# A dense idle matmul behind each of three one-row bias matmuls, in a transformer block on eight cores

## The chip, the cores and the metric

The kernel runs on the eight NeuronCores of one Trainium2 chip, two dies of four cores each. Every core runs the same program on its own 256 of the 2048 rows of the sequence, and no core waits for another. The metric is the device time of the slowest core in microseconds (us). Line numbers (L1640) are those of the kernel before the change.

## What is computed

The reference is a chain of four residual layers on x of 2048 x 128 in float32, with 16 heads of 8:

```python
x = x + attn_a(layernorm(x))   # full attention over 2048 positions, with rotary embedding
x = x + ffn(layernorm(x))      # a mix of each row with the row before it, a gate and a squared relu
x = x + attn_b(layernorm(x))   # "second attention": each position attends over its own 16 heads
x = x + ffn(layernorm(x))
```

In this order of axes, the second attention makes scores of 16 x 16 per position. Its projection is `qkv = x @ W_qkv + b_qkv`, and the bias is not zero.

## The kernel before

Each core keeps two tiles of 128 own rows (`QT` = 2), and one "halo" row, the last of the core before it, which the mixing in the second ffn layer needs. The first attention fills the time up to about 125 us. The tail behind it goes layer by layer, each a chain of small steps that pass from TensorE to ScalarE and VectorE and back.

All engines run a list of instructions in the order of the source. On TensorE, at the edit, that order is:

- the last matmuls of the first ffn layer: keys, gates and values (`keys_of`, `gates_of`, `values_of`, L1617 to L1626), and the value product of the halo row (L1649);
- three bias matmuls (`qkv_bias`, L1640). A bias is added to a projection by a matmul whose stationary operand is one row of ones (`ones_row`, one partition of the array's 128) and whose moving operand is one row of the bias. Two write 128 x 256 (query and key for each tile), one writes 16 x 384 (the halo row). They start the accumulation of the PSUM banks that the projections finish;
- a fourth bias matmul for the values of both tiles (L1657). It waits for `x_new`, as VectorE reads its bank for the ffn layer until then;
- `stay_warm(2, 0, 2)`: a wait for the variances and then two idle matmuls (`keep_warm`, L1573), whose results nothing reads;
- the transposes of the normalized rows xn (`turn_own`, L1568), which need VectorE's L1101, and two idle matmuls;
- the projections of query and key (L1664) and of the values (L1667), the transpose (L1597) and the projection (L1673) of the halo row;
- the sums of the score products over the 8 elements of a head, as matmuls with the identity (L1680), which VectorE feeds with products (L1167, L1168) and folded halves (L1219, and L635 on GpSimd).

An idle matmul is this, and it goes to PSUM bank 7, which no other work uses while these run:

```python
for _ in range(n):
    pe.matmul(bank(7), kst[0:ALL_ROWS, 1, 0:P], kst[0:ALL_ROWS, 1, 0:CHUNK], start=True, stop=True)
```

It has 114 rows, 128 columns of weights and 512 moving columns in bf16. A float32 matmul shows as two instructions in the trace.

Of the kernel before, what the change touches and what calls it, by code (L numbers as in the profile page):

```python
# [45 lines left out]
WARM_UP, WARM_TURN, WARM_KEYS, WARM_MAX = 14, 2, 2, 2  # L46
WARM = (5, (1, 3), (0, 2), (3, 3))
WARM_COPY = 2
HALO = 2
HR = H * HALO  # L50
SLOTS = 3
# [22 lines left out]

C_IDENT, C_QMASK, C_BLOCK, C_SEL, C_EXCH = 0, P, P + HR, 2 * P + HR, 2 * P + HR + HALO
N_CONST = C_EXCH + HALO

OWN0 = 1 + HALO

ROWS_TURNED = {"attn": 0, 1: QT, 2: 2 * QT, "ctx": 3 * QT, 3: 4 * QT}  # L80
ROWS_BANK, QK_BANK, V_BANK, SCORE_BANK, SUM_BANK, CTX_BANK = (0, 1), (2, 3), 4, (6, 7), (0, 1), (6, 7)
PROJ_BANK, KEY_BANK, GATE_BANK, VAL_BANK = (2, 3), (2, 3), (0, 1), (4, 6)
HALO_ROWS = {1: HALO, 2: 1, 3: 1}
HALO_BANK = {1: 5, 2: 6, 3: 5}
# [78 lines left out]
def build(nc, x_in, xh_in, table_in, w_early_in, w_late_in, cols_in, const_in, dmask_in, ones_in, sel_in, out):  # L163
    with ExitStack() as ctx:
        def sb(name, shape, dt=F32):
            return ctx.enter_context(nc.sbuf_tensor(name, shape, dt))
# [50 lines left out]
        attn = sb("attn", [P, QT, P])  # L217
        attnT = sb("attnT", [P, HALO + OWN])

# [119 lines left out]
        def bank(n, a=0, b=CHUNK):  # L339
            return psum[:, n, a:b]  # L340
# [4 lines left out]
        def late(n, m=1):  # L345
            return w_late[:, n:n + m, :].rearrange("p k n -> p (k n)")
# [913 lines left out]
        def _(pe):  # L1260
# [309 lines left out]
            def keep_warm(n):  # L1570

                for _ in range(n):
                    pe.matmul(bank(7), kst[0:ALL_ROWS, 1, 0:P], kst[0:ALL_ROWS, 1, 0:CHUNK], start=True, stop=True)  # L1573
# [12 lines left out]
            def turn_own(layer):  # L1586
                for t in range(QT):
                    pe.wait_ge(xn2_ready, QT * (layer - 1) + t + 1)
                    turn_rows(xn2, ROWS_BANK, t)
# [21 lines left out]
            def keys_of(f, t):  # L1611
                a, b = (t * P + (HALO if t > 0 or f > 0 else 0), HALO + (t + 1) * P)
                pe.wait_ge(xT_ready, QT * 2 * f + t + 1)
                if (f, t) == (1, 0):
                    pe.wait_ge(xTh_ready, 3)
                to = bank(KEY_BANK[t], 0, b - a)
                pe.matmul(to, w_mu[:, 2, :], xT[:, 1 + a:1 + b], start=True, stop=False)  # L1617
                pe.matmul(to, w_mu[:, 3, :], xT[:, a:b], start=False, stop=True).then_inc(key_ready, 1)
# [16 lines left out]
            turn_own(1)  # L1635
            keep_warm(WARM_COPY)

            def qkv_bias(to, ones, at, n):

                pe.matmul(to, ones, late(BQKV_ROW, 3)[0:1, at:at + n], start=True, stop=False)  # L1640
# [10 lines left out]
            ones_row = v32[0:1, 0:P // H, :, HD]  # L1651
            for t in range(QT):
                qkv_bias(bank(QK_BANK[t], 0, 2 * P), ones_row, 0, 2 * P)
            pe.wait_ge(gateh_ready, 1)
            qkv_bias(psum[0:H, 5, 0:QKV], v32[0:1, 0, :, HD], 0, QKV)
            pe.wait_ge(x_new, 2 * QT - 1)
            pe.matmul(bank(V_BANK, 0, QT * P).rearrange("p (t n) -> p t n", t=QT), ones_row,  # L1657
                      late(BQKV_ROW + 2)[0:1].unsqueeze(1).to_broadcast([1, QT, P]), start=True, stop=False)
            stay_warm(2, *WARM[2])
            turn_own(2)  # L1660
            keep_warm(WARM_COPY)
            for t in range(QT):
# [62 lines left out]
            turn_own(3)  # L1725
            keep_warm(WARM_COPY)
            keys_of(1, 0)
# [117 lines left out]
```

## Time and profile before

| | |
|---|---|
| Time, median of 3 runs | 167.74 us (167.5 to 168.01) |
| Profiled execution, its own time | 167.33 us |
| Span of its slowest core (core 6) | 165.4 us |
| Spans of all cores | 164.0 to 165.4 us |
| TensorE busy | 149.7 us, 90% of the span |
| VectorE busy | 127.9 us, 77% |
| ScalarE busy | 112.7 us, 68% |
| GpSimd busy | 83.3 us, 50% |
| Chain that ended last, by engine | TensorE 60%, VectorE 20%, ScalarE 14% |

A span goes from a core's first instruction to its last, and the time is some 1.9 us longer than the slowest span. The granted clock is the share of 2.4 GHz at which TensorE was allowed to run. In the rows, PE is TensorE, PEld its weight loads, DVE VectorE, ACT ScalarE, POOL GpSimd. Busy time of a matmul holds the end of its pipeline, so that consecutive ones overlap.

### The profile page before, as it was taken

What the parts mean: (1) busy time and instruction counts of PE and PEld (TensorE: products, weight loads), DVE (VectorE), ACT (ScalarE), POOL (GpSimd) and SP (SyncE); (2) the same over time, 40 slices, a digit from 0 to 9 for tenths busy, and PEclk for the clock granted to TensorE, in tenths of its full rate; (3) what the DMA queues carried; (4) which work ended last, traced back from release to release, by engine and by line L of the source; (5) the groups of instructions that cost most, each with busy time, mean ns of one, the idle gap of its engine ahead of it and who ended that gap; (6) DMA issues with size and microseconds to landing.
All of it is one profiled execution on the core that took longest, in us unless ns stands there. A gap on an engine that the chain in (4) does not pass through costs nothing.

```text
span 165.4 us, 3639 instructions; the slowest of 8 cores (164.0 to 165.4 us)
## 1 busy us (share of the span) xinstructions
PE 149.7 (90%) x1310; PEld 70.7 (43%) x1313; DVE 127.9 (77%) x253; ACT 112.7 (68%) x229; POOL 83.3 (50%) x169
## 2 busy tenths in 40 slices
PE   7999899887889999998998999988898999999883
PEld 2347464422313333434333333322334747578652
DVE  2789979886889999899999999980005683889764
ACT  3398676369916979798797998989957652515252
POOL 8947759763347775486759854322000002556200
PEclk9999999999999999999999999999999985899999
DMA  5891015555334232331322200000000000000001
GB/s 115 226 273 36 2 48 141 80 74 60 59 57 52 36 38 41 52 42 17 43 24 28 21 4 6 4 0 3 4 0 0 0 4 0 2 0 0 0 0 38
DMA packets 9963, 6.75 MB, mean 41 GB/s; under 512 B 6858, under 2 KB 8028, under 8 KB 9940
## 3 DMA queue, kind: packets, MB, share of 16 engines
q1 hardware_dynamic: 7480, 5.10, 14.4%
q0 software_dynamic: 2464, 1.40, 8.1%
q8 instruction: 11, 0.18, 0.5%
q14 instruction: 8, 0.07, 0.1%
HBM read 3.38 MB, written 0.33 MB: 22 GB/s over the span
## 4 chain that ended last, share of the span: by engine, by line
PE 60%; DVE 20%; ACT 14%; issue 5%; DVEq 0%
DVE mpart L1020 14%; PE psum L1516 11%; PE psum L1459 8%; PE psum L1498 7%; ACT probs L782 7%; PE psum L1265 5%; PE psum L1680 3%; PE psum L1686 3%; PE psum L1321 3%; PE psum L1573 2%; ACT probs L704 2%; PE psum L1347 2%; PE psum L1301 2%; PE psum L1302 2%; PE psum L1640 1%
## 5 line engine op out<-in xcount | busy, mean ns | idle before, releaser
L782 ACT ACTIVATE probs<-psum 128x512 f32<-128x512 f32 x128 | 69.6, 596 | 14.8 <-PE psum L1498 12.1
L1020 DVE TENSOR_REDUCE mpart<-psum 128x1 f32<-128x1024 f32 x64 | 74.9, 1219 | 5.0 <-PE psum L1459 4.9
L1516 PE MATMUL psum<-probs,v 128*32 128x256 f32 x512 | 40.0, 390 | 1.1 <-ACT acc_sb L790 1.1
L1459 PE MATMUL psum<-kst,qst 50*128 50x512 bf16 x128 | 25.0, 387 | 1.9 <-DVE mpart L1020 1.2
L402 POOL DMA_DIRECT2D kst<-k_parts x42 | 23.8, 578 | 0.3 <-POOL k_parts L497 0.3
L1498 PE MATMUL psum<-qst,kst 50*128 50x256 bf16 x224 | 21.8, 270 | 1.5 <-ACT probs L782 1.0
L527 POOL DMA_DIRECT2D qst<-nmax_row x28 | 16.3, 585 | 4.1 <-POOL nmax_row L524 4.1
L1459 PEld LDWEIGHTS psum<-kst,qst 50*128 50x128 bf16 x128 | 6.2, 93 | 27.3 <-issue 16.2
L1516 PEld LDWEIGHTS psum<-probs,v 128*32 128x32 f32 x512 | 10.8, 108 | 14.1 <-issue 9.4
L522 POOL CAST nmax_row<-nmax 128x2 bf16<-128x2 f32 x14 | 2.6, 184 | 24.3 <-DVE nmax L1027 24.3
L1265 PE MATMUL psum<-acc_sb 128*128 128x512 bf16 x35 | 11.8, 450 | 2.7 <-DVE acc_sb L955 1.2
L1498 PEld LDWEIGHTS psum<-qst,kst 50*128 50x128 bf16 x224 | 8.5, 93 | 10.7 <-ACT probs L782 6.4
L1035 DVE TENSOR_REDUCE o_sum<-psum 128x36 f32<-128x72 f32 x8 | 1.8, 229 | 13.3 <-PE psum L1525 13.3
L653 ACT ACT_TABLE_LOAD x8 | 10.3, 1283 | 0.8 <-PEq L1839 0.7
L576 POOL TENSOR_TENSOR xa<-xa,w_late 128x256 f32<-128x256 f32 x1 | 0.7, 722 | 17.8 <-DVE xnh L1082 17.8
L1573 PE MATMUL psum<-kst 114*128 114x512 bf16 x23 | 7.4, 423 | 0.4 <-DVE mv L1091 0.4
L1265 PEld LDWEIGHTS psum<-acc_sb 128*128 128x128 bf16 x38 | 3.1, 110 | 8.3 <-issue 5.6
L1686 PE MATMUL psum<-probs,const 128*128 128x128 f32 x52 | 6.3, 279 | 0.3 <-DVE probs L1184 0.3
L476 POOL TENSOR_SCALAR probs<-x,rstd,shift 128x128 f32<-128x128 f32 x11 | 5.0, 467 | 3.2 <-DVE shift L896 3.1
L1686 PEld LDWEIGHTS psum<-probs,const 128*128 128x128 f32 x52 | 6.0, 192 | 0.9 <-DVE probs L1184 0.5
L537 POOL TENSOR_TENSOR attn<-o_sum,o_rden 128x32 f32<-128x32 f32 x7 | 1.7, 249 | 8.3 <-DVE o_rden L1037 8.3
L881 DVE BATCH_NORM_STATS2 stats<-x 128x6 f32<-128x128 f32 x16 | 3.4, 276 | 2.9 <-DMA x<-in_x 2.9
(215 smaller groups left out, 226.0 us busy)
## 6 DMA issues: line engine op xcount, KB each, us to landing
x<-in_x SPq DMA_DIRECT2D x4, 256.0 KB, 5.1
w_late<-in_w_late SPq DMA_DIRECT2D x1, 832.0 KB, 6.2
kst<-k_parts SPq DMA_DIRECT2D x14, 48.0 KB
kst<-k_parts POOLq DMA_DIRECT2D x14, 48.0 KB, 2.7
kst<-k_parts SPq DMA_DIRECT2D x14, 32.0 KB
kst<-k_parts POOLq DMA_DIRECT2D x14, 32.0 KB, 2.7
qst<-nmax_row POOLq DMA_DIRECT2D x28, 0.5 KB, 2.0
qst<-nmax_row SPq DMA_DIRECT2D x28, 0.5 KB, 2.0
```

The source lines that it names most:

```text
L402: queue.dma_start(kst[a + first:a + first + n * HD, h, :], k_parts[h * HD:(h + 1) * HD, part, half].rearrange("r n t -> r (n t)").unsqueez ...
L476: last = pool.tensor_scalar(xn[:, n, :], x[:, n, :], rstd[:, n:n + 1], shift[:, n:n + 1], ALU.mult, ALU.add)
L527: pool.dma_start(*row_write(h, 0, k)).then_inc(rows_landed[0][h % 2], 16)
L653: act.activation(warm[:, n:n + 1], eps[:], func)
L782: act.activation(probs[:, (h // 2) % 2, h % 2, KT_ITEM * g:KT_ITEM * (g + 1), :].rearrange("p t n -> p (t n)"), bank(n % SLOTS), ACT.Exp, ...
L1020: dve.tensor_reduce(mpart[:, h % 2, qt, n:n + 1], max_banks(use), AX_X, ALU.max).then_inc(max_taken, 1)
L1265: pe.matmul(to, warm_rows[:, 0:to.shape[0]], warm_rows[:], start=True, stop=True)
L1459: last = pe.matmul(max_banks(use)[:, half * CHUNK:(half + 1) * CHUNK], qst[a:b, h, own], kst[a:b, h, n * CHUNK:(n + 1) * CHUNK], start=Tru ...
L1498: last = pe.matmul(bank((first + half) % SLOTS)[:, k * OWN:(k + 1) * OWN], kst[a:b, h, t * P:(t + 1) * P], qmx[a:b, h, :] if h < FIRST_ROW ...
L1516: last = pe.matmul(acc_strips(pair)[STRIP * s:STRIP * (s + 1), :], v32[:, t, 2 * pair + e, :], probs[:, pair % 2, e, t, :], start=(it == 0 ...
L1573: pe.matmul(bank(7), kst[0:ALL_ROWS, 1, 0:P], kst[0:ALL_ROWS, 1, 0:CHUNK], start=True, stop=True)
L1686: last = pe.matmul(bank(SUM_BANK[t], 0, P), ident, prod[:, 2 + t, g * P:(g + 1) * P], start=(g == 0), stop=(end and g == slices[-1]))
```

## The change

One more constant, and one idle matmul behind each call of `qkv_bias`, three in all. The second and the third bias matmul follow the idle one of the bias before them; the third idle matmul stands in front of the wait for `x_new` and the value bias.

```diff
 WARM_COPY = 2
+WARM_BIAS = 1
 HALO = 2
...
             for t in range(QT):
                 qkv_bias(bank(QK_BANK[t], 0, 2 * P), ones_row, 0, 2 * P)
+                keep_warm(WARM_BIAS)
             pe.wait_ge(gateh_ready, 1)
             qkv_bias(psum[0:H, 5, 0:QKV], v32[0:1, 0, :, HD], 0, QKV)
+            keep_warm(WARM_BIAS)
             pe.wait_ge(x_new, 2 * QT - 1)
```

## Rows read from the trace of the kernel before

**Rows 1.** The page, busy tenths and granted clock in 40 equal slices of the span.

```profile
PE   7999899887889999998998999988898999999883
...
PEclk9999999999999999999999999999999985899999
```

**Rows 2.** Span and mean granted clock of four of the cores.

```profile
core 0: 164.1 us, clock 0.990
...
core 2: 165.3 us, clock 0.978
core 3: 165.1 us, clock 0.990
...
core 6: 165.4 us, clock 0.979
```

**Rows 3.** Chain of waits of core 6 in time: start, us, engine, line.

```profile
133.13 1.94 PE psum L1640 x6
135.07 1.15 PE psum L1657 x2
136.22 0.96 PE psum L1573 x2
...
142.50 5.63 PE psum L1680 x24
```

**Rows 4.** Timeline of VectorE, core 6: start, us, engine, line, operation.

```profile
135.59 0.35 DVE L1101 TENSOR_SCALAR xn<-xa,mv,rstd 128x128 f32<-128x128 f32 x1
```

**Rows 5.** Stretches, core 6: length, then busy time by engine, then granted clock.

```profile
133.00:135.00 2.00, 2.00 (x9) 1.09 (x7) 1.66 (x9) 1.57 (x4) 0.00 (x0) 1.00 0.00 0
135.00:137.00 2.00, 2.00 (x6) 0.88 (x6) 1.22 (x6) 0.00 (x0) 0.00 (x0) 0.50 0.00 0
...
141.00:143.00 2.00, 1.65 (x7) 0.78 (x7) 2.00 (x2) 1.72 (x4) 0.91 (x1) 0.79 0.00 0
```

**Rows 6.** The same view of core 3.

```profile
135.00:137.00 2.00, 2.00 (x6) 0.87 (x5) 1.76 (x8) 0.20 (x2) 0.00 (x0) 0.83 0.00 0
...
139.00:141.00 2.00, 1.71 (x9) 1.29 (x7) 1.15 (x2) 0.78 (x3) 1.12 (x2) 0.82 0.00 0
```

**Rows 7.** The same view of core 0.

```profile
137.00:139.00 2.00, 2.00 (x7) 1.69 (x7) 1.19 (x3) 0.71 (x4) 0.96 (x2) 0.57 0.00 0
```

**Rows 8.** Timeline of TensorE, core 6: start, us, engine, line, operation, count.

```profile
128.27 0.82 PE L1573 MATMUL psum<-kst 114*128 114x512 bf16 x3
...
135.00 1.22 PE L1657 MATMUL psum<-w_late,v 1*128 1x256 f32 x2
...
138.26 1.91 PE L1664 MATMUL psum<-w_late,xT 128*128 128x256 f32 x4
...
142.43 5.68 PE L1680 MATMUL psum<-probs,const 128*128 128x256 f32 x24
```

**Rows 9.** The same view of core 0.

```profile
135.18 0.81 PE L1657 MATMUL psum<-w_late,v 1*128 1x256 f32 x2
135.92 0.60 PE L1573 MATMUL psum<-kst 114*128 114x512 bf16 x2
...
137.02 1.80 PE L1664 MATMUL psum<-w_late,xT 128*128 128x256 f32 x4
```

**Rows 10.** The same view of core 3.

```profile
135.61 0.81 PE L1657 MATMUL psum<-w_late,v 1*128 1x256 f32 x2
...
138.46 1.66 PE L1664 MATMUL psum<-w_late,xT 128*128 128x256 f32 x4
...
146.65 1.13 PE L1680 MATMUL psum<-probs,const 128*128 128x256 f32 x4 [0.18 <-DVE probs L1219]
```

**Rows 11.** The same view of core 2.

```profile
136.21 0.81 PE L1657 MATMUL psum<-w_late,v 1*128 1x256 f32 x2
...
138.47 1.91 PE L1664 MATMUL psum<-w_late,xT 128*128 128x256 f32 x4
```

**Rows 12.** Timeline of VectorE, core 3, first product of the scores.

```profile
139.85 1.22 DVE L1167 TENSOR_TENSOR probs<-kf,psum 128x1024 f32<-128x1024 f32 x1 [0.98 <-ACT kf L848]
```

## The prediction

> **What bounds the kernel now.** I read the page's slices first. TensorE is busy in nine tenths of nearly every slice, and its granted clock is whole everywhere except in slices 33 to 35, 132 to 145 us (8, 5, 8 tenths), where it drops although the engine stays busy [rows 1]. That is the place of the edit. The spans of the cores come next: 164.1 to 165.4 us, and the slowest core sets the time [rows 2]. Then the chain of waits of the slowest core, from 133 us: the one-row bias matmuls of line 1640 (1.94 us), that of line 1657 (1.15), two idle matmuls of line 1573 (0.96) and so on to the score sums of line 1680 at 142.50, with almost only TensorE in it [rows 3]. So here nothing hides an instruction added to TensorE. VectorE confirms it: the second half of xn is written at 135.59 + 0.35 = 135.94 [rows 4], and the chain is still in bias matmuls until 136.22 [rows 3].
>
> Then the clock, core by core, which is what the edit plays for. Core 6 has clock 1.00 until 135.0, 0.50 at once after it, and by the mean of 0.79 over 141 to 143 gets it back 0.84 us into that stretch, at 141.84: 6.8 us at half speed [rows 5]. Core 3 has a mean of 0.83 over 135 to 137, so it falls at 136.32, and 0.82 over 139 to 141, so it is whole again at 139.72: 3.4 us [rows 6]. Core 0 has 0.57 over 137 to 139, so it falls at 137.28 [rows 7]. The fall always comes behind or inside the run of one-row matmuls, at a moment that differs by core by over 2 us. TensorE is 2.00 us busy of 2.00 in front of core 6's fall. The levels are 2.4 and 1.2 GHz.
>
> **The change, part by part.** It adds three idle matmuls of 512 bf16 columns, one behind each bias matmul of line 1640. It removes and moves nothing, and adds no wait and no DMA.
>
> Their price at full clock: three such matmuls took 0.82 us [rows 8] and two took 0.60 [rows 9] (each figure holds the same pipeline end), so one is 0.82 - 0.60 = 0.22 us, and three are 0.65. At half clock two took 0.96 in the chain [rows 3], some 0.45 each, 1.3 for three. Nothing in the trace shows a dense matmul between two one-row ones. It can be cheaper: the six pieces of line 1640 take 1.94 us, where pieces of 256 columns stream in 5.68 / 24 = 0.24 at most [rows 8], so 4 x 0.24 + 2 x 0.36 = 1.7; at least 0.2 of the stretch is weight loading that an insert could cover, and with 0.22 a piece it is 0.4. It can be dearer: behind the last bias of core 0 the next matmul starts 0.74 us after two pieces that stream in 0.43 [rows 9], so a switch may lose 0.1, and there are six. Bounds: 0.25 to 1.25 at full clock. I take 0.65, because the rows of idle matmuls between dense ones are the nearest in kind.
>
> What this moves. From the start of line 1657 to the first projection (line 1664) is 137.02 - 135.18 = 1.84 us on core 0, all at full clock [rows 9], and 138.26 - 135.00 = 3.26 on core 6, all at half [rows 8]: a factor of 1.77. Core 3 needed 138.46 - 135.61 = 2.85, a mixture [rows 10]. With the inserts its line 1657 starts at 136.26, and its fall at 136.32 would then put the whole piece at half speed: 136.26 + 3.2 = 139.5, against 138.46. So the 0.65 becomes 1.05, since work that ran before the fall now runs behind it. Core 2: 138.47 - 136.21 = 2.26 [rows 11], of which by the same factor (3.26 - 2.26) / 0.77 = 1.3 us was at full clock; 0.65 of that is left, the rest of 1.19 takes 2.1, together 2.75, and the first projection comes at 139.6, 1.15 later.
>
> From there to the end there are two routes. By VectorE: the first product (line 1167) starts 139.85 - 138.46 = 1.39 behind the first projection on core 3 [rows 10, 12], the last score sum, released by VectorE, ends at 146.65 + 1.13 = 147.78, 7.93 behind that product, and the span ends 17.3 later (165.1) [rows 2, 10]. By TensorE: on core 6, wholly at half speed, the sums start 142.43 - 138.26 = 4.17 behind the first projection and take 5.68, to 148.11, and again 17.3 to 165.4 [rows 2, 8]. Neither has slack, so a later first projection goes into the end in full.
>
> Does the clock come back as early? In core 6's first 3.4 us at half speed (135.0 to 138.4) the engine finished line 1657, four idle matmuls, two transposes and 0.15 us of projections, and stayed at half; in core 3's (136.3 to 139.7) there were 1.26 us of projections, and it rose [rows 8, 10]. With its first projection at 139.5, core 3 looks like core 6: I expect a second such stretch on cores with an early fall. Then the TensorE route holds: 139.5 + 4.17 + 5.68 + 17.3 = 166.65; without it 139.5 + 1.39 + 7.93 + 17.3 = 166.1. Core 2 by its shift: 165.3 + 1.15 = 166.45.
>
> What the change can win. The inserts put 0.65 us of dense work into a run of 3.1 us of one-row work. On core 6 two of the three lie before its fall, which may then not come: its first projection would be at 135.00 + 0.65 + 1.84 = 137.5 and its span about 163.7. Core 0's fall may go as well. But the middle cores 2 and 3 have the one-row run right in front of their falls, and three inserts thin it without ending it. The rescued cores are not the slowest any more; the others set the time.
>
> The Trainium skill speaks against the edit ("TensorE: Matmul & The Clock Gate", section "Why this matters for your kernels"): an engine kept busy, with no long gaps between its matmuls, holds the full clock. The trace disagrees: the clock fell on an engine 2.00 us busy of 2.00 [rows 5]. By that rule idle matmuls in a gapless stretch would give nothing and only cost their 0.65 us and what it turns into.
>
> **The sum.** Slowest core 166.45 to 166.65 against 165.4; the profiled execution took 167.33, 1.93 more than its span, so 168.4 to 168.6. The median of the runs, 167.74, lies 0.41 above the profiled one, since the moment of the fall varies; both kernels draw anew, so I put part of that on top: **168.6 us**, 0.5% slower.
>
> **The rivals.** (a) **The clock holds on every core, and the kernel is faster.** Then VectorE's route counts from a first projection 0.65 + 1.84 behind the old start of line 1657, its first product comes 1.39 - 0.43 = 0.96 later (two pieces of 256 columns at full speed), and core 2, which gets there last, ends at 136.21 + 2.49 + 0.96 + 7.93 + 17.3 = 164.9: 166.8 us. It decides if all eight cores escape; one that does not costs the gain. For it: the 0.65 us of dense work spread over the run. Against: the middle cores. 12%. (b) **The inserts cost their bare price or less, and the falls pass over to places where they cost no more**: no work slides from full to half speed, core 6 is rescued, and the slowest is 165.3 + 0.65 = 165.95, or 165.55 if the inserts cover weight loads: 167.5 to 167.9, no difference. For it: the gaps in line 1640's stretch. 18%. (c) **Switching between one-row and dense weights is dear**: 0.1 on each of six switches, doubled where at half speed, another 0.6 to 0.7: 169.2. 15%. The Trainium skill, same page, section "Part 3: Packing small matmuls — row/col tiling", has weight loads overlap a running matmul only in other row groups; the idle matmuls in pairs, 0.22 us apart with loads of their own, show none of that [rows 8, 9].
>
> **How the numbers follow.** The forecast has 55%, (a) 12%, (b) 18%, (c) 15%. The range of 167.5 to 169.3 takes in the forecast, (b) and (c) and leaves out (a). A measurement can tell about 0.3% (0.5 us) from no change. Faster by over 0.3% is (a), 0.12; within 0.3%, up to 168.24, is (b), 0.18; slower is the rest, 0.70.
>
> **What would show it.** Right: line 1657 starts 0.65 us later against line 1649 (2.25 us before, if 2.9 after); most cores still show a stretch at clock 0.5 behind it; the first projection comes 1.0 to 1.2 us later on cores falling at line 1657 or behind; some of those have 6.8 us at half speed instead of 3.4; a core whose fall used to come earliest or latest is now whole or falls elsewhere; from the end of the score sums to the end there are still 17.3 us. Wrong: all clocks at 1.00 in the slices 33 to 36 of the page (a); line 1657 less than 0.4 us later (b); over 1.0 us later at full clock (c).

## The result, and the profile after

The changed kernel takes 169.62 us (median of 4 runs, 169.44 to 169.94) where the kernel before took 167.88 beside it: a ratio of 1.0107, with a 95% interval of 1.0081 to 1.0134. That is 1.1% slower. The forecast was 0.5% slower, 168.6 us with a range up to 169.3, so the direction was right and the size and the range were not. All ratios leave out slow executions: five of the ten runs of the version with six inserts below, and one of the four in the repetition of the changed kernel.

The page of the changed kernel, the lines that answer to [rows 1]:

```profile
PE   7999899986989999998999999988888999999883
...
PEclk9999999999699999999999999999999985899999
```

(The slice with a 6 near the front, at about 42 us, comes in some cores of either kernel; core 2 of the kernel before has one.) The stretch of lower clock in slices 33 to 35 is still there. Its cores, to be held against [rows 2]:

```profile
core 0: 167.5 us, clock 0.980
core 1: 166.4 us, clock 0.990
...
core 3: 164.7 us, clock 1.000
...
core 6: 167.5 us, clock 0.978
core 7: 167.7 us, clock 0.969
```

One core of the eight, core 3, kept its whole clock, and even that one takes 164.7 us. The lines of code moved by one to three: the bias matmuls are L1641, the halo value matmul in front of them L1650, the value bias L1660, the first projection L1667, the score sums L1683. TensorE of core 3, all at full clock, in the columns of [rows 8]:

```profile
133.08 0.38 PE L1650 MATMUL psum<-w_late,xnT 128*1 128x128 f32 x2
133.38 0.81 PE L1641 MATMUL psum<-w_late,v 1*128 1x256 f32 x2
134.12 0.39 PE L1574 MATMUL psum<-kst 114*128 114x512 bf16 x1
134.44 0.81 PE L1641 MATMUL psum<-w_late,v 1*128 1x256 f32 x2
135.18 0.39 PE L1574 MATMUL psum<-kst 114*128 114x512 bf16 x1
135.50 0.83 PE L1641 MATMUL psum<-w_late,v 1*16 1x384 f32 x2
136.26 0.39 PE L1574 MATMUL psum<-kst 114*128 114x512 bf16 x1
136.58 0.81 PE L1660 MATMUL psum<-w_late,v 1*128 1x256 f32 x2
```

Read the starts. From one idle matmul to the next thing it is 0.32 us, not 0.22, and a bias pair behind an idle matmul takes 0.74 us until the next start. The value bias begins 136.58 - 133.08 = 3.50 us behind the halo value matmul (3.51 on core 7, by the rounding of the starts), where before it began 2.25 behind it (135.18 on core 0 in [rows 9], with its L1649 at 132.93). So three inserts cost 1.26 us at full clock, not 0.65.

The chain of waits of the slowest core, 7, which answers to [rows 3]:

```profile
133.74 0.38 PE psum L1650 x2
134.12 0.74 PE psum L1641 x2
134.86 0.32 PE psum L1574
...
136.24 0.76 PE psum L1641 x2
136.99 0.32 PE psum L1574
137.32 1.15 PE psum L1660 x2
138.47 0.96 PE psum L1574 x2
...
140.71 1.71 PE psum L1667 x4
```

and the clock of that core, in the columns of [rows 5]:

```profile
135.00:137.00 2.00, 2.00 (x7) 0.81 (x6) 1.65 (x8) 0.58 (x3) 0.00 (x0) 1.00 0.00 0
137.00:139.00 2.00, 2.00 (x5) 0.85 (x6) 0.28 (x2) 0.00 (x0) 0.00 (x0) 0.57 0.00 0
139.00:141.00 2.00, 2.00 (x8) 1.29 (x7) 0.50 (x2) 0.67 (x3) 0.00 (x0) 0.50 0.00 0
...
143.00:145.00 2.00, 1.65 (x6) 0.60 (x5) 2.00 (x3) 1.48 (x2) 0.67 (x1) 0.72 0.00 0
```

The clock falls at 137.28 and is whole again at 144.1: 6.8 us at half speed. The fall comes just as the value bias starts (137.25), so everything from there to the projections runs at half speed. In this execution six of the eight cores have 6.8 us of it, where one had before. On four of the six (0, 2, 5 and 6) the fall comes earlier still, among the bias matmuls and inserts, and their value bias starts 3.72 to 4.01 us behind L1650. Core 2, whose L1650 starts at 133.29, is the latest of them:

```profile
135.72 1.11 PE L1641 MATMUL psum<-w_late,v 1*16 1x384 f32 x2
136.76 0.60 PE L1574 MATMUL psum<-kst 114*128 114x512 bf16 x1
137.30 1.22 PE L1660 MATMUL psum<-w_late,v 1*128 1x256 f32 x2
```

### The profile page after: what moved, and what is told of

The parts are those of the page before. It is cut to its first block, busy times and chain, and to the rows that moved or that the text cites. A ratio compares the mean times of both kernels' runs of the same rounds, so it can differ in the third digit from the quotient of the medians.

```text
span 167.7 us, 3648 instructions; the slowest of 8 cores (164.7 to 167.7 us)
## 1 busy us (share of the span) xinstructions
PE 152.4 (91%) x1316; PEld 71.4 (43%) x1316; DVE 127.8 (76%) x253; ACT 112.8 (67%) x229; POOL 83.4 (50%) x169
## 4 chain that ended last, share of the span: by engine, by line
PE 58%; DVE 20%; ACT 13%; issue 5%; DMA 3%; SPq 0%; DVEq 0%
DVE mpart L1021 14%; PE psum L1517 11%; PE psum L1460 8%; PE psum L1499 8%; ACT probs L783 7%; PE psum L1683 3%; PE psum L1574 3%; PE psum L1689 3%; DMA probs<-in_table 3%; PE psum L1322 2%; PE psum L1266 2%; ACT probs L705 2%; PE psum L1348 2%; PE psum L1302 2%; PE psum L1303 2%
## 5 line engine op out<-in xcount | busy, mean ns | idle before, releaser
L1517 PE MATMUL psum<-probs,v 128*32 128x256 f32 x512 | 40.5, 394 | 1.1 <-ACT acc_sb L791 1.1
L1574 PE MATMUL psum<-kst 114*128 114x512 bf16 x26 | 8.5, 419 | 0.4 <-DVE mv L1092 0.4
L1683 PE MATMUL psum<-probs,const 128*128 128x256 f32 x24 | 5.7, 388 | 0.0
```

What stands on the lines that cost most here:

```text
L1517: last = pe.matmul(acc_strips(pair)[STRIP * s:STRIP * (s + 1), :], v32[:, t, 2 * pair + e, :], probs[:, pair % 2, e, t, :], start=(it == 0 ...
L1683: last = pe.matmul(bank(SCORE_BANK[t], 0, H * H), ident, prod[:, t, d * H * H:(d + 1) * H * H], start=(d == 0), stop=(d == QK_SLICES - 1))
```

## The experiments

The spans of all cores in all runs are a second source of evidence, as the mean clock of a core tells how many stretches at half speed it had, though not where. 38 runs of the kernel before, made beside the experiments, give 304 core spans: 32 with a clock of at least 0.995 (called whole; median span 162.95 us), 120 between 0.985 and 0.995 (165.1) and 152 below, at 0.977 to 0.98, which is two half-speed lengths of 3.4 us each (165.6). The changed kernel, in two lots of 4 runs, 64 spans: 17 whole (164.4), 11 between, 26 from 0.975 to 0.985 (167.5) and 10 lower (168.0).

**Where the second half of the price comes from: the three idle matmuls in one block.**

```diff
-                keep_warm(WARM_BIAS)
             pe.wait_ge(gateh_ready, 1)
             qkv_bias(psum[0:H, 5, 0:QKV], v32[0:1, 0, :, HD], 0, QKV)
-            keep_warm(WARM_BIAS)
+            keep_warm(3 * WARM_BIAS)
```

> The three idle matmuls stand in one block behind the third bias matmul instead of one behind each. Theory (switching between dense and one-row weights is what made the stretch 1.26 us longer instead of 0.65): the block costs 0.32 + 2 x 0.22 = 0.75 us, so the value bias (L1660) starts 3.0 us behind the halo value matmul (L1650) on cores at full clock, against 2.25 before and 3.51 after. The one-row run in front of the block is as long as before the change, so cores fall at least as often; time 168.9 to 169.3. Rival (an idle matmul in this stretch costs 0.42 wherever it stands): 3.5 us and 169.6.

168.94 us, ratio 1.0078 (1.005 to 1.0106). Its core 1, at full clock up to the value bias, in the columns of before:

```profile
133.55 0.38 PE L1650 MATMUL psum<-w_late,xnT 128*1 128x128 f32 x2
133.86 2.01 PE L1641 MATMUL psum<-w_late,v 1*128 1x256 f32 x6
135.80 0.82 PE L1574 MATMUL psum<-kst 114*128 114x512 bf16 x3
136.55 0.81 PE L1659 MATMUL psum<-w_late,v 1*128 1x256 f32 x2
```

The value bias starts 3.00 us behind the halo value matmul: 0.75 for three inserts, as the theory of the switch had it. The same work costs 0.5 us less when it is not scattered. The cores fell as often as before the change, too: 4 of 40 core spans were whole, against 32 of 304.

**Inserts of one row instead of 114.**

```diff
+                for _ in range(n):
+                    pe.matmul(bank(7), kst[0:1, 1, 0:P], kst[0:1, 1, 0:CHUNK], start=True, stop=True)
```

> As the changed kernel, but the three idle matmuls read one row instead of 114, so they take time and are not dense. Theory (the clock falls for what the rows hold, and dense inserts save some cores): the value bias starts no later than with the dense ones (3.0 to 3.5 us behind L1650), but no core keeps its whole clock, where 5 of 32 core spans of the changed kernel did, and most get 6.8 us at half speed; time 169.0 to 170.0. Rival (any busy time is as good, the inserts' density does nothing): the same share of cores at clock 1.00 as with the dense ones.

168.53 us, ratio 1.0045 (1.003 to 1.006), on its core 1:

```profile
133.66 0.38 PE L1655 MATMUL psum<-w_late,xnT 128*1 128x128 f32 x2
133.96 0.81 PE L1646 MATMUL psum<-w_late,v 1*128 1x256 f32 x2
134.62 0.37 PE L1642 MATMUL psum<-kst 1*128 1x512 bf16 x1
134.83 0.59 PE L1646 MATMUL psum<-w_late,v 1*128 1x256 f32 x2
...
136.56 0.78 PE L1665 MATMUL psum<-w_late,v 1*128 1x256 f32 x2
```

Now the bare price shows: 134.83 - 134.62 = 0.21 per insert, and 2.90 - 2.25 = 0.65 for three (0.66 on other cores). The number of rows of the insert alone makes the difference between 0.66 and 1.26. That start is earlier than the 3.0 to 3.5 that I expected, and the time lies under my 169.0 to 170.0. On the clock my expectation was wrong in its absolute form: 6 of 48 core spans were whole, not none. That is about the share of the kernel before (32 of 304, 11%); the dense inserts have 17 of 64, 27%, in two lots of 5 and 12 of 32. So scattered dense work does seem to save some cores, as it was meant to, while thin work shows no such gain; 48 spans are few, and the 6 and the 17 alone would not prove it. The slowest of the eight cores was not a whole one in any run of the changed kernel.

**Six dense inserts.** `WARM_BIAS = 2`.

> Two dense idle matmuls behind each bias matmul, six in all. Theory: each of the second ones stands behind an idle one and costs the bare 0.22, so the value bias starts at 3.51 + 0.65 = 4.16 us behind L1650 at full clock, and more cores keep their clock, half of them or more; where one falls the time is 170 to 170.6, and if all eight escape it is 168.0 (136.0 + 0.65 + 1.26 + 1.84 + 0.96 + 7.93 + 17.3 = 165.9, plus 1.9). I expect 170.0, since one core that falls is enough. Rival (switching has no price of its own, each idle costs 0.42): 4.8 us.

170.46 us at the median of all ten runs, 1.6% over the kernel before, where I expected 170.0; the ratio is 1.0103 (1.0066 to 1.0139) for the five faster runs. The value bias starts 4.16 us behind L1650 at full clock on its core 1, as expected: the second idle matmul of each pair costs 0.22. 32 of 80 core spans were whole, less than the half I expected. The one run in which no core had a clock below 0.985 took 168.14 us, all others 169.3 or more. More dense work saves more cores, and the price rises as fast.

**The cause itself taken away: bias matmuls with 128 rows.** The identity as weights and the bias, which `w_late` already holds on all 128 partitions, as moving operand give the same sum; no idle matmul is added.

```diff
-                pe.matmul(to, ones, late(BQKV_ROW, 3)[0:1, at:at + n], start=True, stop=False)
+                pe.matmul(to, ones, late(BQKV_ROW, 3)[:, at:at + n], start=True, stop=False)
...
-            ones_row = v32[0:1, 0:P // H, :, HD]
+            ones_row = ident
...
-            qkv_bias(psum[0:H, 5, 0:QKV], v32[0:1, 0, :, HD], 0, QKV)
+            qkv_bias(psum[0:H, 5, 0:QKV], ident[:, 0:H], 0, QKV)
```

(and the value bias at L1657 likewise, with `late(BQKV_ROW + 2)` on all partitions).

> The kernel before, without idle matmuls added; the four bias matmuls take the identity as weights and the bias replicated on all 128 partitions as moving operand, so the same numbers are added by matmuls of the same columns and 128 rows. Theory (one-row matmuls are what costs the clock): clock 1.00 on every core in 133 to 143 us, the first projection 4.0 us behind L1649 or earlier on all cores, slowest span 136.2 + 1.84 + 0.96 + 7.93 + 17.3 = 164.2 and a time of 166.1, 1% faster than before. Rival (the fall comes from something else there, such as the transposes or the waits): falls as before and 167.7 to 168.

165.54 us, ratio 0.9865 (0.9849 to 0.9881): 1.35% faster than before, 2.4% faster than the changed kernel, and a little below the 166.1 that I expected. Its core 7, stretches and then TensorE:

```profile
135.00:137.00 2.00, 2.00 (x9) 0.83 (x9) 1.69 (x8) 0.51 (x3) 0.00 (x0) 1.00 0.00 0
137.00:139.00 2.00, 2.00 (x13) 1.55 (x12) 1.27 (x5) 1.20 (x5) 0.52 (x1) 1.00 0.00 0
139.00:141.00 2.00, 1.65 (x7) 0.85 (x8) 2.00 (x3) 1.80 (x4) 0.73 (x3) 1.00 0.00 0
```

```profile
133.68 0.38 PE L1649 MATMUL psum<-w_late,xnT 128*1 128x128 f32 x2
133.99 1.88 PE L1640 MATMUL psum<-w_late,const 128*128 128x256 f32 x6
135.80 0.70 PE L1657 MATMUL psum<-w_late,const 128*128 128x256 f32 x2
...
137.51 1.03 PE L1664 MATMUL psum<-w_late,xT 128*128 128x256 f32 x4
```

TensorE is as busy as ever, the columns are the same, and the clock stays at 1.00 on all eight cores of the profiled execution in this stretch, where all eight of the kernel before fell. The first projection comes 3.83 or 3.84 us behind L1649 on every core, against 4.1 to 5.5 before. So it is these matmuls, not waiting and not idle time, that cost the clock. Their rows are what the edit was made for, but it changes three more things: the weights are the identity instead of ones, they are read from neighbouring elements, and the stretch is shorter (value bias 2.12 behind L1649, not 2.25). The two experiments below speak against the last two: with ones from neighbouring elements cores still fall, and with a stretch of 2.79 none does. What the weights hold was not varied with the rows kept.

**Is it the strided weights?** The ones of the one-row weights lie 32 elements apart in `v32`. Here they are read from a tile of 128 neighbours, in the changed kernel.

```diff
+            pool.memset(ones_flat[:], 1.0)
...
-            ones_row = v32[0:1, 0:P // H, :, HD]
+            ones_row = ones_flat[:]
```

> The changed kernel, with the ones of the one-row weights read from 128 consecutive elements instead of every 32nd. Theory (the price beyond 0.22 us comes from changing between a one-row and a 128-row tile: the weight load then starts only when the matmul before it has streamed): the value bias (L1660) still starts 3.4 to 3.5 us behind the halo value matmul at full clock, and the time stays at 169.3 to 169.9. Rival (the strided weights load slowly and cannot hide): each pair of bias pieces behind a dense matmul gets 0.2 shorter, 2.9 us and 168.6.

```profile
133.82 0.38 PE L1652 MATMUL psum<-w_late,xnT 128*1 128x128 f32 x2
134.13 0.69 PE L1643 MATMUL psum<-w_late,ones_flat 1*128 1x256 f32 x2
134.76 0.39 PE L1576 MATMUL psum<-kst 114*128 114x512 bf16 x1
135.08 0.69 PE L1643 MATMUL psum<-w_late,ones_flat 1*128 1x256 f32 x2
...
137.09 0.69 PE L1662 MATMUL psum<-w_late,ones_flat 1*128 1x256 f32 x2
```

Between the two: 3.27 us, neither 3.5 nor 2.9. A bias pair takes 134.76 - 134.13 = 0.63 us in front of an insert instead of 0.74, and the insert still 0.32. So 0.11 per pair goes with the strided load, whose 128 weights take 0.30 us against 0.18 here. Even so the stretch is 1.02 us longer than before the change, not 0.65, so at least 0.37 us of the excess is no matter of the stride; how the rest divides stays open, as the neighbouring ones were not run without the inserts. The time, 170.54 us (ratio 1.0119, 1.0081 to 1.0156), is over my range. It can't well be held against the changed kernel: L1652 (L1650 there) starts at 133.77 us or later on all cores, against 133.08 to 133.74, so something in front of the edit was later, perhaps through the added memset. The clock still fell between 130 and 145 us on five of the eight profiled cores, so the stride is not what costs it.

**The inserts where nothing changes its rows.** The 128-row bias matmuls and the three idle matmuls of the change together.

> The bias matmuls with 128 rows (identity as weights) and the three idle matmuls of the change. Theory (between tiles of the same rows an idle matmul costs its bare 0.22 us, and the clock holds already): value bias at 2.12 + 0.65 = 2.8 us behind the halo value matmul, clock whole on all cores in this stretch, 166.2, 0.65 us over the same kernel without the idle matmuls (165.54). Rival (0.42 each whatever the neighbours): 3.4 us and 166.8.

```profile
132.78 0.38 PE L1650 MATMUL psum<-w_late,xnT 128*1 128x128 f32 x2
133.09 0.70 PE L1641 MATMUL psum<-w_late,const 128*128 128x256 f32 x2
133.62 0.38 PE L1574 MATMUL psum<-kst 114*128 114x512 bf16 x1
133.84 0.59 PE L1641 MATMUL psum<-w_late,const 128*128 128x256 f32 x2
...
135.56 0.60 PE L1660 MATMUL psum<-w_late,const 128*128 128x256 f32 x2
```

The value bias starts 2.78 us behind (2.79 on other cores), 0.67 over the version without inserts, and an insert costs 133.84 - 133.62 = 0.22 us between matmuls of 128 rows. Clock 0.998 or 1.000 on all cores of this execution. 166.59 us, ratio 0.9916 (0.9885 to 0.9947): against 0.9865 that is about 0.5%, 0.85 us, where 0.65 was expected; against the repetition of the version without inserts (0.9889, below) the intervals overlap. Once the clock holds, the trace shows the inserts as a cost with nothing in return; in the time, that loss is at the limit of what can be told.

**The idle matmuls that were there already.** The 128-row version with `WARM = (5, (1, 3), (0, 0), (3, 3))`, so without the two in front of the transposes.

> The 128-row bias matmuls without the two idle matmuls that stand in front of the transposes. Theory (the clock holds without them, since no one-row run is left): the second transpose must wait for VectorE's second half of xn, 3.2 us behind the halo value matmul, where it starts at 3.2 now, so only the first transpose comes earlier, by 0.4: 165.3 to 165.5. Rival (the idle time they filled, 0.4 us, brings the fall back on some cores): 166.5 to 167.5.

166.08 us, ratio 0.989 (0.9862 to 0.9919). The first transpose comes 0.44 us earlier (2.65 against 3.09 us behind L1649), the second waits 0.30 us for VectorE, and the first projection starts at 3.84 us as in the version that keeps them (3.83). The clock held, so the rival is out, but the time is over the 165.3 to 165.5 that I expected. Nothing was to be had there, since xn was next in line; the time isn't told apart from that of the version that keeps them.

**Both once more, on one chip.**

> The changed kernel once more, beside the 128-row version on one chip. Theory: 1.0 to 1.2% slower than before; cores whose clock stays whole span 164.4 to 165.2 us (1.5 over those of before), cores with two stretches at half speed 167.2 to 168 (1.9 over). Rival (the 169.62 was a draw of late starts): 168.6 to 169.0.

> The kernel before with 128-row bias matmuls once more. Theory: no core falls between 130 and 145 us in any run, the slowest core 163.7 to 164.3, a time of 165.5 to 166.0, 1.1 to 1.4% under before. Rival (the 165.54 was a draw): falls on some cores and 167 or more.

The changed kernel: 170.0 us, ratio 1.0123 (1.009 to 1.0156), whole cores at a median of 164.35 us and those of 0.975 to 0.985 at 167.5. The 128-row version: 165.89 us, ratio 0.9889 (0.987 to 0.9908), no fall between 130 and 145 us on any core of the profiled execution. In its two lots together 55 of 64 core spans were whole and none lay below 0.985. The changed kernel came out slightly slower than my upper end, 1.2%.

## Why the prediction was wrong in size

**What bounds the kernel, and that nothing hides the inserts: right.** The chain above runs through all three, with no wait in it.

**The price of an insert: the step that failed.** I put it as "I take 0.65, because the rows of idle matmuls between dense ones are the nearest in kind", with bounds of 0.25 and 1.25. It is 1.26 at full clock, at the upper bound. The term left out of the value was the price of changing between one-row and dense weights. The nearest rows were those of the bias pairs in [rows 9]; I used them only for the upper bound, 0.1 for each of six switches. The argument for the lower bound did not hold either: the inserts covered no weight loads. By the starts above, the three inserts take 3 x 0.32 instead of 3 x 0.22, the pair behind the first insert takes 0.74 instead of 0.53, and the pair in front of it 0.74 instead of 0.65 (by the single instructions of core 0, the 1.94 us of line 1640 were 0.65, 0.53 and 0.76): 0.96 + 0.21 + 0.09 = 1.26. One-row inserts (0.66), one block (0.75) and 128-row neighbours (0.67) each take most of the excess away, which shows it to come with the change of rows. It was rival (c), which I gave 15%; its mechanism and price were right, and its time of 169.2 still 0.4 too low. Rival (b), in which no work slides to half speed, is refuted by the same starts.

**The shift from full to half speed: right.** From the start of the value bias to the first projection core 7 takes 140.51 - 137.25 = 3.26 us, the figure of a piece wholly at half speed. The size of the shift followed the wrong price. I expected the first projection 1.0 to 1.2 us later; on the six cores that fall at the value bias or before it, it starts 6.77 to 7.27 us behind L1650, where the largest distance before was core 6's 5.51, so 1.3 to 1.8 later than even that.

**The two routes to the end: right.** With the measured price in my own sum for a core that falls at the value bias: 3.51 + 3.26 + 4.17 + 5.68 + 17.3 = 33.9 us behind L1650, and core 7 ends 33.95 behind it, at 167.7. With the right first term and the starts of L1649 on cores 3 and 5 of the kernel before (133.36 and 133.68) the sum would have read 167.3 to 167.6, and the time 169.2 to 169.5.

**A second length at half speed on more cores: seen, but not shown to be the change's doing.** The profiled execution had six such cores against one. Over all spans, those below 0.985 are 36 of 64 against 152 of 304, 56% and 50%, and the one figure also counts falls nearer the front. Each of the 38 runs of the kernel before had a core with two lengths, but whether both lay at the edit, as on core 6, or one nearer the front, as on core 2, only a profile tells. What the change did to them is the price: the medians of the group 0.975 to 0.985 are 165.6 and 167.5, 1.9 apart, of the whole ones 162.95 and 164.4, 1.45 apart. The 0.45 more would fit inserts, and work pushed by them, at half speed; no run separates it.

**Rescued cores that do not help: right.** 27% of the spans are whole instead of 11%, and the slowest core never is. Rival (a) needed all eight; one run of the version with six inserts comes near it, at 168.14, and the inserts had by then cost more than the clock returned.

**A fully busy engine loses its clock: as the prediction read it.** TensorE was 2.00 us busy of 2.00 in front of the fall in the kernel before and in the changed one, and the fall went when the one-row matmuls were replaced by 128-row ones. The Trainium skill's rule that an engine without long gaps holds its full clock ("TensorE: Matmul & The Clock Gate", section "Why this matters for your kernels") is not borne out here. Loads of 128 or 114 rows hide behind matmuls of 128 rows (0.22 us per insert), and where the weights change between 1 and 114 rows the next start comes 0.1 to 0.2 us later. The Trainium skill's rule on weight loads, same page, section "Part 3: Packing small matmuls — row/col tiling", is that they overlap with a running matmul only in other row groups; the runs do not agree with it either.

## What to carry to other kernels

When the clock falls on a busy TensorE, look at what its matmuls occupy before adding idle ones: a bias added through one row of ones streams as many columns as one added through the identity with a replicated bias, and here the latter was worth 1.1 to 1.35% where idle inserts lost 1.1%. Price an added matmul by profile rows with the same neighbours, and see whether it changes the tile of weights: scattered inserts paid almost double. In a program whose time is that of the slowest of eight cores, a measure that rescues some cores and taxes all of them loses, and the moment of the fall should be read over many runs, not in one profile.

## What the runs showed of the hardware

- Changes between one-row and 114-row weights at full clock: an insert takes 0.32 us until the next start instead of 0.22, a one-row fp32 pair 0.74 instead of 0.65 in front of the first insert, and 0.74 instead of 0.53 between two inserts. With weights read from neighbouring elements such a pair takes 0.63.
- With matmuls of one row, the clock fell to half in 89% of core spans of the kernel before somewhere along the program, and on all 8 profiled cores between 130 and 145 us; with the same columns on 128 rows none of 16 profiled cores fell there, and none of 16 more in the two variants of that version.
- An idle matmul of one row leaves the share of whole cores where it was (6 of 48 spans against 32 of 304); the dense one raises it when scattered (17 of 64 with three, 32 of 80 with six), and not in one block (4 of 40).
- What stays open is what decides between one length at half speed (3.4 us) and two, and how thin a tile may be before it costs the clock: only 1, 114 and 128 rows were tried.
